# Loads and constants of the memory stage moved ahead of the experts' products, and the Gelu table recalled after each gate

**Profile.** One profiled execution on the slowest core, in us unless ns is written; L12 is line 12 of the kernel. 1 busy time (PEld: TensorE's weight loads), 2 busy tenths in 40 slices (PEclk: granted clock), 3 DMA queues, 4 the chain that ended last, 5 costly groups with the idle time before them and its releaser, 6 DMA issues. The chain is left out here.

```text
span 394.2 us, 4974 instructions; the slowest of 8 cores (384.8 to 394.2 us)
## 1 busy us (share of the span) xinstructions
PE 311.8 (79%) x1588; PEld 230.9 (59%) x1588; DVE 287.3 (73%) x861; ACT 157.6 (40%) x307; POOL 86.7 (22%) x101
## 2 busy tenths in 40 slices
PE   0597398889898889289999999979975959579813
PEld 0346368346454444189999558969974748255502
DVE  4499961888999857855946688876988767883562
ACT  0312147627456775050331325844461312653200
POOL 8315213820000000220573211170001001510020
PEclk9999575558999999955989999996996697955856
DMA  6708339200214000060333004840000000000000
GB/s 115 229 6 116 46 60 127 83 2 0 79 32 110 1 2 2 1 210 3 108 106 108 1 0 93 111 143 1 2 2 0 0 1 2 0 0 0 2 0 27
DMA packets 24914, 18.99 MB, mean 48 GB/s; under 512 B 6616, under 2 KB 22552, under 8 KB 24888
## 3 DMA queue, kind: packets, MB, share of 16 engines
q1 hardware_dynamic: 23336, 18.25, 21.1%
q10 hardware_dynamic: 1552, 0.42, 0.7%
HBM read 15.13 MB, written 0.26 MB: 39 GB/s over the span
## 5 line engine op out<-in xcount | busy, mean ns | idle before, releaser
L932 DVE CUSTOM_DVE_ANT_0 bank<-bank,mask 128x512 f32<-128x512 f32 x64 | 43.1, 706 | 3.6 <-PE bank L1180 3.3
L1180 PE MATMUL bank<-k_stack,q_stack 128*128 128x512 f32 x64 | 31.9, 541 | 2.7 <-DVE mx L932 2.7
L955 DVE SCALAR_TENSOR_TENSOR probs<-e,cntT 128x512 f32<-128x512 f32 x40 | 27.1, 685 | 8.0 <-ACT e L735 7.9
L1199 PE MATMUL bank<-q_stack,k_stack 128*128 128x512 f32 x64 | 27.2, 443 | 4.6 <-ACT e L735 2.9
L735 ACT ACTIVATE e<-bank 128x512 f32<-128x512 f32 x40 | 23.0, 597 | 13.1 <-PE bank L1199 13.0
L1959 PE MATMUL bank<-e_w_high,wqkv_high 128*128 128x256 f32 x64 | 19.7, 308 | 7.1 <-DVE wqkv_low L1782 7.1
L2362 POOL TENSOR_TENSOR m_rstd<-m_ve,m_neg_half 128x2 f32<-128x2 f32 (+1 forms) x9 | 7.6, 840 | 80.3 <-DVE m_ve L2508 50.5
L1959 PE MATMUL bank<-wqkv_high,e_nT_high 128*128 128x384 f32 x64 | 24.7, 386 | 0.0
L1199 PEld LDWEIGHTS bank<-q_stack,k_stack 128*128 128x128 f32 x64 | 12.5, 196 | 19.8 <-issue 9.2
L1959 PE MATMUL bank<-wqkv_low,e_nT_high 128*128 128x384 f32 x64 | 24.1, 376 | 0.0
L1959 PE MATMUL bank<-wqkv_high,e_nT_low 128*128 128x384 f32 x64 | 23.9, 374 | 0.0
(11 more groups left out here) (393 smaller groups left out, 860.7 us busy)
## 6 DMA issues: line engine op xcount, KB each, us to landing
room<-in_L_ffn_w_dram SPq DMA_DIRECT2D x8, 512.0 KB, 3.8
q_stack<-wqkv_high SPq DMA_DIRECT2D x12, 128.0 KB, 5.5
k_stack<-wqkv_high SPq DMA_DIRECT2D x8, 128.0 KB, 5.7
room<-in_L_ffn_k_proj_dram SPq DMA_DIRECT2D x2, 512.0 KB, 5.4
m_fw_raw<-in_L_ffn_o_proj_dram SPq DMA_DIRECT2D x1, 1024.0 KB, 7.1
m_fw_raw<-in_L_attn_w2T_dram SPq DMA_DIRECT2D x1, 1024.0 KB
ft<-in_xT_dram SPq DMA_DIRECT2D x1, 512.0 KB, 8.9
x<-in_x_dram SPq DMA_DIRECT2D x1, 512.0 KB, 11.2
```

The lines of the kernel that those rows point to most:

```text
L932: dve.tensor_tensor_reduce(f.ap[:, :], f.ap[:, :], mask[:, i, :], 1.0, TINY, ALU.add, ALU.max, mx[:, i, hd:hd + 1]).then_inc(f.read, 1)
L955: dve.scalar_tensor_tensor(out=probs[:, k % (2 * HG), :], in0=e[:, weighed_before(k) % AHEAD, :], scalar=1.0, in1=cntT[:, t, :], op0=ALU.m ...
L1180: pe.matmul(f.ap[:, :], q_stacks[g][:, hd % HG, i * P:(i + 1) * P], k_stacks[g // 2][:, hd % HG, :], start=True, stop=True).then_inc(f.ful ...
L1199: pe.matmul(f.ap[:, :], k_stacks[g // 2][:, n, t * P:(t + 1) * P], q_stacks[g][:, n, :], start=not logged, stop=True).then_inc(f.full, 1)
```

**Old kernel.**

| what | value |
|---|---|
| time before, median of 3 runs | 394.01 us (392.44 to 394.37) |
| span of the profiled execution, slowest core | 394.2 us |
| fastest core of that execution | 384.8 us |
| TensorE busy | 311.8 us (79%) |
| VectorE busy | 287.3 us (73%) |
| ScalarE busy | 157.6 us (40%) |
| GpSimd busy | 86.7 us (22%) |
| SyncE issues the memory stage's loads | from 240.03 us on |
| GpSimd prepares constants and weights | 258.34 to 265.09 us |
| the experts' products on TensorE | from 241.47 us on |

**Task.**

```python
# third sublayer, its second half: 8 experts, each weighted by a gate
n2 = _layernorm(hs, ln2_w, ln2_b)
rw2 = _gating(n2.reshape(b * t, c), moe_sim, moe_gates, MIN_MOE).reshape(b, t, -1)
inter = jax.nn.gelu(jnp.einsum('btc,eci->btei', n2, w1), approximate=False)
moe_out = jnp.einsum('btei,eic,bte->btc', inter, w2, rw2)
return hs + moe_out
# fourth: a circuit and a feed-forward network
attn_out = quantum_circuit(xh).reshape(B, T, C)      # cumprod(cos(v))
x1 = layer_norm(x + attn_out, gamma1, beta1)
q = quantum_circuit(x1[..., :nq])
h = jnp.einsum('btq,fq->btf', q, w1) + b1
ffn_out = jnp.einsum('btf,cf->btc', jax.nn.relu(h), w2) + b2
return layer_norm(x1 + ffn_out, gamma2, beta2)
# fifth: gates from the tokens and the context, log_D, its maxima, and C / normalizer @ v
```

**Modification.** The loads of the memory stage are issued right behind the last expert piece, except the two matrices of the feed-forward network, which follow when their places are free, each with a semaphore of its own. GpSimd prepares the constants and weights right after the pieces; the part that writes `minus_head` (which lies in `kT`) becomes `prepare_head_selectors` and comes between the residual of unit 0 and the next power operation. A one-column Gelu follows each Exp gate and the first Sin on ScalarE.

```diff
--- before.py
+++ after.py
@@ -1345,7 +1345,6 @@
         inner = [w[:, 0, 0:2 * IC * UT // (3 * FW) + 1, :].rearrange("p e h -> p (e h)")[:, 0:2 * IC * UT]
                  .rearrange("p (s h q) -> p s h q", s=2, h=IC) for w in wqkv]
         stage = [keep["x3"][:, :, :].rearrange("p i d -> p (i d)"), gelu[:, :, :, :].rearrange("p s h q -> p (s h q)")]
-        weights["loads"] += [(ow[:, :, :], a["L1_attn_w2T"].rearrange("(k p) n -> p k n", p=P))]
         weights["minus_head"] = kT[0:MSTACK, :].rearrange("p (h q) -> p h q", h=MH)
 
 
@@ -1469,12 +1468,14 @@
 
                     sp.wait_ge(low_ready, n - STAGES + 1)
                 sp.dma_start(staged[n], src).then_inc(piece_in[n % STAGES], 16)
+            for dst, src in weights["loads"]:
+                sp.dma_start(dst, src).then_inc(weights["in"], 16)
             sp.wait_ge(low_ready, len(pieces))
+            sp.dma_start(weights["fw1_raw"], a["L1_attn_w1_stack"]).then_inc(weights["fw1_in"], 16)
             for i in range(UN):
                 done = plan[("o", 1, E_ // 2 - 1, i)]
                 sp.wait_ge(done.full, done.at(0))
-            for dst, src in weights["loads"]:
-                sp.dma_start(dst, src).then_inc(weights["in"], 16)
+            sp.dma_start(ow[:, :, :], a["L1_attn_w2T"].rearrange("(k p) n -> p k n", p=P)).then_inc(weights["fw2_in"], 16)
 
         @block.gpsimd
         def _(pool):
@@ -1509,13 +1510,17 @@
                 for n, ((high, low), _) in enumerate(pieces):
                     pool.wait_ge(high_ready, n + 1)
                     pool.tensor_tensor(low, staged[n], high.bitcast(F32), ALU.subtract).then_inc(low_ready, 1)
+                prepare_memory_weights(pool, weights)
                 root(0)
                 residual(0)
+                for i in range(UN):
+                    scored = plan[("score", 1, i)]
+                    pool.wait_ge(scored.full, scored.at(0))
+                prepare_head_selectors(pool, weights)
                 root(0)
                 root(1)
                 residual(1)
                 root(1)
-                prepare_memory_weights(pool, weights)
                 root(0)
                 root(0)
             assert count == [ROOTS, ROOTS - 2]
@@ -1602,14 +1607,18 @@
                 softmax(1)
                 probT(1)
                 copy_out(("attnT", 1), attnT[1], UT)
-                act.activation(first_gelu[:, :], ln_b[0][:, 0:1], ACT.Gelu)
+                def bring_gelu():
+                    act.activation(first_gelu[:, :], ln_b[0][:, 0:1], ACT.Gelu)
+
+                bring_gelu()
                 normed(1, 0)
                 def memory_high(piece):
 
                     if piece == 0:
-                        act.wait_ge(weights["in"], 16 * len(weights["loads"]))
+                        act.wait_ge(weights["fw1_in"], 16)
                         act.copy(weights["fw1"], weights["fw1_raw"]).then_inc(weights["high"], 1)
                     else:
+                        act.wait_ge(weights["fw2_in"], 16)
                         of = slice((piece - 1) * 2, piece * 2)
                         act.copy(weights["fw2"][0][:, of, :], weights["fw2_raw"][:, of, :]).then_inc(weights["high"], 1)
 
@@ -2107,12 +2119,13 @@
          "narrow": {k: sb(f"{k}_0", [P, UN, CD]) for k in ("angle16", "turned16")},
          "ones_row": sb("ones_row", [MH, UT]), "neg_half": sb("neg_half", [P, PAIR * MH]),
          "in": ctx.enter_context(nc.semaphore("m_weights_in")),
+         "fw1_in": ctx.enter_context(nc.semaphore("m_first_matrix_in")),
+         "fw2_in": ctx.enter_context(nc.semaphore("m_second_matrix_in")),
          "cleared": ctx.enter_context(nc.semaphore("m_cleared")),
          "ready": ctx.enter_context(nc.semaphore("m_weights_ready")),
          "high": ctx.enter_context(nc.semaphore("m_weights_high")),
          "low": ctx.enter_context(nc.semaphore("m_weights_low"))}
-    w["loads"] = [(w["fw1_raw"][:, :], a["L1_attn_w1_stack"]),
-                  (w["gate_raw"][:, :, 0:MH], a["L1_xattn_igate_kernel"].rearrange("(k p) n -> p k n", p=P)),
+    w["loads"] = [(w["gate_raw"][:, :, 0:MH], a["L1_xattn_igate_kernel"].rearrange("(k p) n -> p k n", p=P)),
                   (w["gate_raw"][:, :, MH:2 * MH], a["L1_xattn_fgate_kernel"].rearrange("(k p) n -> p k n", p=P)),
                   (w["gate_bias"][0:MH, :], a["L1_xattn_igate_bias"].rearrange("(s o) -> s o", o=1)),
                   (w["gate_bias"][FROW:GROWS, :], a["L1_xattn_fgate_bias"].rearrange("(s o) -> s o", o=1)),
@@ -2133,7 +2146,6 @@
 
     pool.memset(w["gate_x"][:, :, :], 0.0).then_inc(w["cleared"], 1)
     pool.memset(w["gate_c"][:, :, :], 0.0).then_inc(w["cleared"], 1)
-    pool.memset(w["minus_head"][:, :, :], 0.0).then_inc(w["cleared"], 1)
     pool.memset(w["max_stack"][:, :].bitcast(F32), 0.0).then_inc(w["ready"], 1)
     pool.memset(w["turned_in"][:, :], 0.0).then_inc(w["ready"], 1)
     pool.memset(w["ones_row"][:, :], 1.0).then_inc(w["ready"], 1)
@@ -2146,15 +2158,8 @@
         pool.memset(w["cos16"][u][:, :, CD:WIDE], 0.0).then_inc(w["ready"], 1)
     pool.memset(w["v1"][:, :, :, MD:MD + 1], 1.0).then_inc(w["ready"], 1)
 
-
-    for n, base in enumerate((0, -LOW)):
-        pool.wait_ge(w["cleared"], 3 + n)
-        pool.affine_select(out=w["minus_head"][:, :, :], in_=w["minus_head"][:, :, :], compare_op=ALU.not_equal,
-                           fill=-1.0, base=base, pattern=[[-1, MH], [0, P]], channel_multiplier=1)\
-            .then_inc(w["cleared"], 1)
-    pool.wait_ge(w["cleared"], 5)
-    pool.tensor_copy(w["minus_head_r"][:, :, :], w["minus_head"][:, :, :]).then_inc(w["ready"], 1)
     pool.wait_ge(w["in"], 16 * len(w["loads"]))
+    pool.wait_ge(w["cleared"], 2)
     for g, to in ((0, 0), (1, FROW)):
         of = slice(g * MH, (g + 1) * MH)
         pool.tensor_copy(w["gate_x"][:, :, to:to + MH], w["gate_raw"][:, 0:DC, of]).then_inc(w["ready"], 1)
@@ -2163,6 +2168,18 @@
     for c in range(DC):
         pool.tensor_tensor(w["weffT"][:, c, :], w["weffT"][:, c, :], w["pooled"][:, :], ALU.add)\
             .then_inc(w["ready"], 1)
+
+
+def prepare_head_selectors(pool, w):
+
+    pool.memset(w["minus_head"][:, :, :], 0.0).then_inc(w["cleared"], 1)
+    for n, base in enumerate((0, -LOW)):
+        pool.wait_ge(w["cleared"], 3 + n)
+        pool.affine_select(out=w["minus_head"][:, :, :], in_=w["minus_head"][:, :, :], compare_op=ALU.not_equal,
+                           fill=-1.0, base=base, pattern=[[-1, MH], [0, P]], channel_multiplier=1)\
+            .then_inc(w["cleared"], 1)
+    pool.wait_ge(w["cleared"], 5)
+    pool.tensor_copy(w["minus_head_r"][:, :, :], w["minus_head"][:, :, :]).then_inc(w["ready"], 1)
 
 
 def angles(dve, step, src, turns, dst, ready):
```

**Forecast.** The prediction took the expert stage's ring of TensorE, VectorE and ScalarE as the bound. Gap -2.5, clock -2.0, Gelu recall -0.3 and late GpSimd +0.5 sum to -4.3 us: 389.8 us, range 386.0 to 393.6 us.

**After the run.** Run time went down by 1.0%.

The changed kernel takes 389.89 us (median of 7 runs, 388.35 to 391.12), and the kernel before, run beside it, 393.90 us. The ratio is 0.990 (0.987 to 0.993), so 4.0 us or 1.0% less. Times are medians of all runs, while the ratios and means leave out single slow runs, over 1.5% above the fastest of the same kernel or with one die behind at a lower clock.

The account below looks back on a forecast made before the run.

Parts of the forecast that it names:

- The gap of 2.94 us comes from the stretched gating: Expert stage: GpSimd's constants stretch VectorE's second gating, so TensorE waits before resuming at 266.11 us; removing this gains 2.5 us.
- ScalarE's wait for the loads ends in the same gap and is no second gain: Expert stage: ScalarE's wait of 2.17 us for the loads ends in TensorE's gap and adds no gain of its own.
- The clock, 2.0 us: Behind TensorE's gap, 260 to 270 us: granted clock 0.76, costing about 2.4 us; minus 2.0 us taken as gain.
- The earlier recall of Gelu, 0.3 us: ScalarE: recalling Gelu earlier saves 0.3 us, as each load of 1.28 us mostly lies in its idle time.
- The early loads make GpSimd late, 0.5 us: GpSimd's additions follow the early loads, while its power operation was wanted at 231.83 us; 0.5 us of loss on average.
- the bound of 231.1 us that the forecast gave: Memory-stage loads: able to start at 208.9 us and having taken 22.2 us before, they land by 231.1 us at the latest.
- the way to a slower kernel that was feared (6 us late): Early loads land near 236 us, GpSimd's power operation comes 6 us late, TensorE idles at lower clock: 397 us; slower 0.07.
- GpSimd's work moved under VectorE operations that read PSUM costs nothing there: The change moves GpSimd's work from VectorE's second gating to under VectorE operations that read PSUM; no cost was counted for this.

**Why the time was predicted rightly, and one cause of two was missed.**

The main cause of the gain is that two holds on the same steps of the experts went together. GpSimd's constants and additions stretched VectorE's second gating, from 2.96 us to between 3.84 and 5.59 us. And ScalarE stood for 2.01 to 6.89 us before its first weight cast, because its semaphore counted all loads of the memory stage. With the early loads but GpSimd's work back under the gating the kernel gained 0.2% (ratio 0.998, 0.997 to 1.000). With GpSimd's work away but the wait left it gained nothing (1.002, 0.999 to 1.004). With both away it takes 389.89 us, ratio 0.990 (0.987 to 0.993). "The stretch" is here the time from the experts' first Gelu to the memory stage's first cast on ScalarE; it fell from 60.45 to 56.18 us by the medians of the eight cores.

- **The time.** 389.8 us was forecast, with a gain of 4.3 us, and the gain measured is 4.0 us. (The kernel before took 394.01 us when that was forecast, and 4.3 us less is 389.7 us.) That the number fits this closely is partly luck, as the next steps show.
- **The gap of 2.94 us comes from the stretched gating: right on the slowest core, and one of two causes.** The 128x16 operation went from 1.89 to 0.17 us, the whole second gating on that core from 5.59 us to 2.96 us, and TensorE's gap to 0.34 us. With GpSimd's work put back alone, the gating takes 4.88 us and TensorE waits 2.24 us. In the kernel before only three of eight cores have such a gap.
- **ScalarE's wait for the loads ends in the same gap and is no second gain: this step failed.** I had read it as slack, since the gating ended later on the one core that I looked at. When the gating was shortened alone, waits of 1.98 to 4.90 us stayed and held the gain back (ratio 1.002; the mean of all cores fell by 0.8 us), and on all eight cores the stretch ended 38.3 to 38.8 us after the cast that waits. A wait that ends before the binding one is the next bound; it is no slack of the change. On five of the eight cores of the kernel before, the gating took only 3.84 to 3.87 us, the wait was 2.95 to 6.89 us, and the stretch ended 38.2 to 38.7 us after the cast: the wait was the binding hold there, and the rows of those cores show it. The two are also coupled. Where the loads landed soonest, GpSimd's additions started soonest and fell under the gating. The sum came out since the change removes both holds.
- **The clock, 2.0 us: its size is borne out where it is paid, but fewer than half of the cores pay it.** In the kernel before three cores of eight have the lower clock behind the gap. With GpSimd's work back, the clock is at 0.89 over 260 to 275 us on four cores, which need 59.7 us for the stretch; the other four, at 1.00 there, need 57.6 us, so 2.1 us lie between. Those four need 1.9 us or so more behind the stretch (91.5 to 92.0 us against 89.2 to 89.7 us), at a mean clock of 0.67 against 0.69. Two cores of the changed kernel, which have no gap, need 91.5 and 91.8 us there at 0.67 too, so that no run shows the gap to be the cause.
- **The earlier recall of Gelu, 0.3 us:** without the recalls the stretch is 0.44 us longer, and the whole (ratio 0.992, 0.990 to 0.995) can't be told from the changed kernel.
- **The early loads make GpSimd late, 0.5 us: nothing in the profiled execution of the changed kernel, up to 1.6 us on a core elsewhere.** On the slowest core they landed at 229.48 us, inside the bound of 231.1 us that the forecast gave, and 18.3 us after the first issue instead of the 17 or so expected. GpSimd was done 0.54 us ahead of need. On another core of that execution its power operation came 1.3 us late, without a delay of the experts. With the recalls of Gelu taken out and the same early loads, it came 4.2 us late on one core and 2.9 us on another, and the experts' first Gelu came 1.6 and 0.3 us later there. So the way to a slower kernel that was feared (6 us late) exists in a milder form, on two of the sixteen cores of these two executions.
- **GpSimd's work moved under VectorE operations that read PSUM costs nothing there: right, though little of it lies there.** The additions start under these operations on three of eight cores, and behind them on the other five. This is VectorE's timeline of the kernel before, and VectorE's and GpSimd's of core 2 of the kernel after:

```profile
224.40 6.01 DVE L1770 SCALAR_TENSOR_TENSOR e_acc<-bank,e_share,e_acc 128x256 f32<-128x256 f32 x14
```

```profile
221.68 6.02 DVE L1782 SCALAR_TENSOR_TENSOR e_acc<-bank,e_share,e_acc 128x256 f32<-128x256 f32 x14
...
226.74 1.41 POOL L2169 TENSOR_TENSOR m_weffT<-m_weffT,m_pooled 128x256 f32<-128x256 f32 x2
```

The 14 operations take 6.01 and 6.02 us, with the additions under the last 1.0 us of them. An operation with both inputs in SBUF, under the same additions, takes 1.70 us in place of 0.28 us, or 1.89 us in place of 0.17 us. The Trainium skill states this on the page "SBUF — State Buffer", section "Who interferes with whom": a VectorE instruction with two SBUF inputs contends with a GpSimd instruction that reads SBUF, and one with at most one SBUF input, outside certain fast modes, does not. The traces agree on both halves.

The early issue itself is not what gains. With all loads still in flight beside the experts, but the large matrix second and on its own semaphore, and GpSimd's constants ahead, the kernel takes 389.03 us (ratio 0.989, 0.985 to 0.992). That kernel leaves out six small GpSimd operations on the loads; the early issue lets those run ahead of the experts too, and what they would cost later was not tried. The same section of the Trainium skill says that a DMA doesn't contend with a compute engine, and this run agrees: loads issued up to 253.64 us left the stretch at 56.72 us, beside 56.62 us in the changed kernel without the recalls of Gelu. By the mean of all cores this kernel gained 4.5 us, and the changed kernel without the recalls 3.3 us. Whether the difference comes from the six operations left out or from GpSimd being late in the other is not shown.

**What to carry to other kernels.**

Where two waits end in the same gap, each is a bound of its own: work out the time with the first one gone and the second one kept, on several cores, before the second is called slack. Loads that are issued earlier must also land before an engine with other work waits for them: here one late landing held GpSimd's next power operation for 4.2 us. Give each consumer a semaphore for what it needs, and issue first what is needed first; one semaphore for 21 loads makes the first consumer wait for the last and largest. Put GpSimd's reads of SBUF under VectorE operations that take an input from PSUM, not under a chain of small ones with both inputs in SBUF.

**What the runs showed of the hardware that was not expected.**

The same gap on TensorE brought the lower clock on some cores and not on others. With GpSimd's work back under the gating, all eight cores had a gap of 2.24 to 2.32 us; four had 0.89 over 260 to 275 us and four had 1.00. The four at 1.00 were longer behind the stretch by nearly as much, so that the sums agree within 0.7 us (148.9 to 149.6 us). What decides between the two is not shown. The profile of one core, and of one stretch, says little on what such a gap costs.

The landing of the same list of loads differed from core to core by more than the gain: in the kernel before, ScalarE's cast that waits for them began between 18.9 us (core 1, 240.50 to 259.36 us) and 23.8 us (core 4, 235.13 to 258.94 us) after the experts' first Gelu.
